# U of even and odd heads as depth-64 products in the two row halves of the array, second sequence's U behind the scores

### What does this kernel compute?

```python
h = layernorm(x) * gamma + beta            # x: 128 x 64 x 128
Q = (h @ Wq)  -> 16 heads of 64
K = (ctx @ Wk), V = (ctx @ Wv)             # ctx: 128 x 64 x 96
attn = softmax(Q K^T, over keys) * 64 ** -0.5
out = x + (attn V).reshape(..., 1024) @ Wo + bo
```

### What was edited?

P^T is kept as two tiles, p_hi and p_lo, each with the even heads of a pair in the lower 64 partitions and the odd heads in the upper 64, as the transposes leave them. So each half of the heads is evicted by one instruction of 128 partitions on ScalarE and one on VectorE, in place of two of 64 partitions on each. The keys' high part stays twice above one another in c_hh, and the low part now too (c_ll; no zeros). U is three depth-64 products for even and three for odd heads of a sequence, issued in turn, even in array rows 0 to 63 and odd in rows 64 to 127, into two banks. A chunk is now a sequence and a parity. Both chunks of the first sequence come before the scores, both of the second right behind them; ScalarE's whole copies are put in a function of their own.

```diff
@@ -159,14 +159,15 @@
         b_lo = sb("b_lo", [P128, QUADS, 3, DQ], F32R)
         c_in = sb("c_in", [P128, GSEQ, DC])
         c_hh = [sb(f"c_hh{i}", [P128, GSEQ, DC], F32R) for i in range(2)]
-        c_l0 = [sb(f"c_l0{i}", [P128, GSEQ, DC], F32R) for i in range(2)]
+        c_ll = [sb(f"c_ll{i}", [P128, GSEQ, DC], F32R) for i in range(2)]
         ct_hi = sb("ct_hi", [DC, GTOK], F32R)
         ct_lo = sb("ct_lo", [DC, GTOK], F32R)
         h_t = [sb(f"h_t{i}", [DQ, GTOK]) for i in range(2)]
         x_in = sb("x_in", [P128, GP, DQ])
         xn = sb("xn", [P128, GP, DQ])
         p_sb = [sb(f"p_sb{i}", [P128, HEADS, NK]) for i in range(2)]
-        p_t = sb("p_t", [P128, HEADS, P128], F32R)
+        p_hi = sb("p_hi", [P128, HP, P128], F32R)
+        p_lo = sb("p_lo", [P128, HP, P128], F32R)
         x_res = [sb(f"x_res{i}", [P128, 2, DQ]) for i in range(2)]
         o_t = sb("o_t", [DQ, DTOK])
         rowmax = sb("rowmax", [P128, HEADS])
@@ -288,16 +288,14 @@
 
             return two_heads(ps_r[:, 4 - 4 * (n % 2), :])
 
-        def pt_half(half, par):
-
-            heads = slice(8 * half + par, 8 * half + 8, 2)
-            return (p_t[0:64, heads, :], p_t[64:128, heads, :],
-                    ps_r[64 * par:64 * par + 64, T_BANK[half], :].rearrange("p (c q) -> p c q", q=P128))
+        def pt_half(p, half):
+
+            return p[:, 4 * half:4 * half + 4, :].rearrange("p c q -> p (c q)")
 
         def u_chunk(u, p, c):
 
-            tok = p % 2 * P128 + c % 2 * 64
-            return u[(p - 2) // 2 % 2][0:DC, 8 * (c // 2):8 * (c // 2) + 8, tok:tok + 64]
+            tok = p % 2 * P128 + c // 2 * 64
+            return u[(p - 2) // 2 % 2][0:DC, c % 2:HEADS:2, tok:tok + 64]
 
         def u_bank(c):
             return ps_r[0:DC, U_BANK[c], :].rearrange("p (h q) -> p h q", q=NQ)
@@ -377,15 +375,13 @@
             pool.wait_ge(ident_zero, 1)
             nc.gpsimd.affine_select(out=ident[:, :], in_=ident[:, :], compare_op=ALU.not_equal, fill=1.0,
                                     base=0, pattern=[[-1, P128]], channel_multiplier=1).then_inc(ident_done, 1)
-            for i in range(2):
-                nc.gpsimd.memset(c_l0[i][:, :, :].bitcast(F32), 0.0).then_inc(zero_done, 1)
 
             def keys_low(it, p, group, buf):
 
                 wait(pool, c_hh_done, it, p, group)
                 wait(pool, ct_done, it, p, group)
-                nc.gpsimd.tensor_tensor(c_l0[buf][0:64, :, :], c_in[0:64, :, :], c_hh[buf][0:64, :, :].bitcast(F32),
-                                        ALU.subtract).then_inc(c_l0_done, 1)
+                nc.gpsimd.tensor_tensor(c_ll[buf][:, :, :], c_in[:, :, :], c_hh[buf][:, :, :].bitcast(F32),
+                                        ALU.subtract).then_inc(c_ll_done, 1)
 
             def norm_root(it, p, group):
                 wait(pool, var_done, it, p, group)
@@ -464,21 +459,22 @@
 
                 if has_u(step_like(it, p)):
                     wait(act, pt_done, it, p, lambda P: u_count(P, 2) + half + 1)
-                    for par in range(2):
-                        high, _, bank = pt_half(half, par)
-                        nc.scalar.activation(high, bank, ACT.Copy).then_inc(pt_hi_done, 1)
+                    nc.scalar.activation(pt_half(p_hi, half), ps_r[:, T_BANK[half], :], ACT.Copy
+                                         ).then_inc(pt_hi_done, 1)
 
             def u_from_bank(it, p, c):
 
                 if has_u(step_like(it, p)):
                     wait(act, u_done, it, p, lambda P: u_count(P, CHUNKS) + c + 1)
                     nc.scalar.activation(u_chunk(u_hi, p, c), u_bank(c), ACT.Copy).then_inc(u_hi_done, 1)
-                    if c >= DVE_CHUNKS:
-                        n = c - DVE_CHUNKS
-
-                        wait(act, u_lo_pool, it, p, lambda P: u_count(P, CHUNKS - DVE_CHUNKS) + n - 1)
-                        nc.scalar.activation(u_all[n][:, :], ps_r[0:DC, U_BANK[c], :], ACT.Copy).then_inc(u_all_done, 1)
-
+
+            def u_whole(it, p, c):
+
+                if has_u(step_like(it, p)):
+                    n = c - DVE_CHUNKS
+
+                    wait(act, u_lo_pool, it, p, lambda P: u_count(P, CHUNKS - DVE_CHUNKS) + n - 1)
+                    nc.scalar.activation(u_all[n][:, :], ps_r[0:DC, U_BANK[c], :], ACT.Copy).then_inc(u_all_done, 1)
 
             for b in range(2):
                 act.wait_ge(w_transposed, 2 + 2 * b)
@@ -542,6 +538,8 @@
                     wait(act, c_in_done, it, p, lambda P: 32 * (P // GP + 2))
                     keys_twice_high((p // GP + 1) % 2)
                 u_from_bank(it, p, 2)
+                u_whole(it, p, 2)
+                u_from_bank(it, p, 3)
                 for n in range(2 if like < EARLY else 0):
                     if (like, n) != (0, 0):
                         second_half(4 * like + 2 + n)
@@ -553,7 +551,7 @@
                     keys_high(it, p, lambda P: P // GP + 3)
                 if has_x(like):
                     queries(it, p, (p // GP + 1) % 2, lambda P: P // GP + 2)
-                u_from_bank(it, p, 3)
+                u_whole(it, p, 3)
 
             run(act, step, last=5)
 
@@ -629,11 +627,9 @@
             def softmax_low(it, p, half):
 
                 if has_u(step_like(it, p)):
-                    for par in range(2):
-                        high, low, bank = pt_half(half, par)
-                        wait(dve, pt_hi_done, it, p, lambda P: u_count(P, 4) + 2 * half + par + 1)
-                        last = nc.vector.tensor_tensor(low, bank, high.bitcast(F32), ALU.subtract)
-                    last.then_inc(pt_lo_done, 1)
+                    wait(dve, pt_hi_done, it, p, lambda P: u_count(P, 2) + half + 1)
+                    nc.vector.tensor_tensor(pt_half(p_lo, half), ps_r[:, T_BANK[half], :],
+                                            pt_half(p_hi, half).bitcast(F32), ALU.subtract).then_inc(pt_lo_done, 1)
 
             def u_low(it, p, c):
 
@@ -847,27 +843,29 @@
                                                p_sb[p % 2][:, heads, :].rearrange("p h k -> p (h k)"), ident[:, :])
                 last.then_inc(pt_done, 1)
 
-            def u_part(it, p, c):
+            def u_pair(it, p, s):
 
                 if not has_u(step_like(it, p)):
                     return
-                s, half = c % 2, c // 2
                 g, seq = (p - 2) // GP % 2, 2 * ((p - 2) % GP) + s
-                if c == 0 and p % GP == 2:
-                    wait(pe, c_l0_done, it, p, lambda P: P // GP + 1)
-                    wait(pe, zero_done, it, p, lambda P: 2)
-                wait(pe, pt_lo_done, it, p, lambda P: u_count(P, 2) + half + 1)
-
-                if c == 0:
+                if s == 0:
+                    if p % GP == 2:
+                        wait(pe, c_ll_done, it, p, lambda P: P // GP + 1)
+                    wait(pe, pt_lo_done, it, p, lambda P: u_count(P + 1, 2))
+
                     wait(pe, u_all_done, it, p, lambda P: u_count(P, CHUNKS - DVE_CHUNKS))
-                elif c == 2 and has_g(step_like(it, p)):
-                    wait(pe, g_out, it, p, lambda P: g_count(P) + 1)
-                elif c == 3:
+                else:
+                    if has_g(step_like(it, p)):
+                        wait(pe, g_out, it, p, lambda P: g_count(P) + 1)
                     wait(pe, u_lo_dve, it, p, lambda P: u_count(P, DVE_CHUNKS) + 1)
-                moving = p_t[:, 8 * half:8 * half + 8, 64 * s:64 * s + 64]
-                nc.tensor.matmul(ps_r[0:DC, U_BANK[c], :], c_hh[g][:, seq, :], moving, start=True, stop=False)
-                nc.tensor.matmul(ps_r[0:DC, U_BANK[c], :], c_l0[g][:, seq, :], moving,
-                                 start=False, stop=True).then_inc(u_done, 1)
+                for keys_part, probs, first, final in ((c_hh, p_hi, True, False), (c_hh, p_lo, False, False),
+                                                       (c_ll, p_hi, False, True)):
+                    for par in range(2):
+                        rows = slice(64 * par, 64 * par + 64)
+                        last = nc.tensor.matmul(ps_r[0:DC, U_BANK[2 * s + par], :], keys_part[g][rows, seq, :],
+                                                probs[rows, :, 64 * s:64 * s + 64], start=first, stop=final)
+                        if final:
+                            last.then_inc(u_done, 1)
 
             def quad_product(q, buf, tok):
 
@@ -931,11 +929,10 @@
                     second_half(2)
                 g_head(it, p, 0)
                 g_head(it, p, 1)
-                u_part(it, p, 0)
-                u_part(it, p, 1)
+                u_pair(it, p, 0)
                 if 0 < like < PAIRS:
                     scores(it, p)
-                u_part(it, p, 2)
+                u_pair(it, p, 1)
                 for n in range(2 if like < EARLY else 0):
                     if (like, n) != (0, 0):
                         second_half(4 * like + 2 + n)
@@ -956,7 +953,6 @@
                     rows(it, p)
                 if has_c(like):
```

(11 more changed lines are left out.)

### What did one profiled run look like?

How to read it: one execution, slowest core, us unless ns; L and a number is a source line. 1 busy time by engine, 2 the same in 40 slices (tenths; PEclk the granted TensorE clock), 3 DMA queues, 4 the chain that set the end, 5 groups by cost and what they waited for, 6 DMA issues and landing times.

```text
span 693.8 us, 12665 instructions
## 1 busy us (share of the span) xinstructions
PE 673.5 (97%) x3900; PEld 485.6 (70%) x3900; DVE 553.9 (80%) x848; ACT 590.8 (85%) x1054; POOL 377.7 (54%) x293
## 2 busy tenths in 40 slices
PE   8998999999999999999999999999999999998877
PEld 7754776776677677667767766766776676676556
DVE  4469788888878888887888888788888878878971
ACT  5679988989888898988889898888989888898762
POOL 2225666475465647556564754656475565645551
PEclk9999999999999999999999999999999999999999
DMA  5104223312322331232333123233312313222222
GB/s 144 55 0 100 51 71 77 84 32 69 91 55 74 76 83 30 68 91 53 76 76 81 33 68 91 51 77 76 77 36 68 91 49 79 61 55 52 63 63 58
DMA packets 97703, 46.59 MB, mean 67 GB/s; under 512 B 21840, under 2 KB 97360, under 8 KB 97680
## 3 DMA queue, kind: packets, MB, share of 16 engines
q1 hardware_dynamic: 97104, 45.76, 27.0%
q10 hardware_dynamic: 576, 0.53, 0.3%
HBM read 16.52 MB, written 4.19 MB: 30 GB/s over the span
## 4 chain that ended last, share of the span: by engine, by line
PE 87%; DVE 8%; ACT 2%; DMA 1%; issue 1%; SPq 0%; POOL 0%; DVEq 0%; POOLq 0%; ACTq 0%
PE ps_s L798 16%; PE ps_r L868 9%; PE ps_r L692 8%; PE ps_r L693 8%; PE ps_r L694 8%; PE ps_r L869 8%; PE ps_r L846 8%; PE ps_o L692 6%; PE ps_o L694 6%; PE ps_o L693 6%; DVE p_t L635 3%; DVE rowsum L653 1%; PE ps_r L699 1%; PE ps_r L911 1%; DVE u_sb L642 1%; PE ps_r L705 1%
## 5 line engine op out<-in xcount | busy, mean ns | idle before, releaser
L414 POOL TENSOR_TENSOR p_sb<-p_sb,rowinv 128x1024 f32<-128x1024 f32 x64 | 121.8, 1903 | 221.2 <-DVE rowinv L657 221.2
L635 DVE TENSOR_TENSOR p_t<-ps_r,p_t 64x512 fp32r<-64x512 f32 x256 | 176.4, 689 | 74.2 <-ACT p_t L469 70.4
L427 POOL TENSOR_TENSOR u_sb<-u_all,u_sb 96x512 fp32r<-96x512 f32 x128 | 163.5, 1288 | 64.8 <-ACT u_all L480 64.7
L475 ACT ACTIVATE u_sb<-ps_r 96x512 fp32r<-96x512 f32 x256 | 145.5, 598 | 40.6 <-PE ps_r L869 39.7
L469 ACT ACTIVATE p_t<-ps_r 64x512 fp32r<-64x512 f32 x256 | 151.9, 593 | 26.7 <-PE ps_r L846 22.0
L460 ACT ACTIVATE g_sb<-ps_r 128x512 f32<-128x512 f32 x240 | 132.2, 599 | 7.8 <-PE ps_r L694 6.4
L798 PE MATMUL ps_s<-g_sb,h_t 128*64 128x512 f32 x512 | 124.0, 605 | 0.4 <-ACT h_t L453 0.4
L692 PE MATMUL ps_o<-u_sb,b_hi 128*128 128x256 f32 (+1 forms) x396 | 117.0, 295 | 0.0
L868 PE MATMUL ps_r<-p_t,c_hh 128*96 128x512 f32 x256 | 110.3, 431 | 5.9 <-DVE p_t L635 5.5
L694 PE MATMUL ps_o<-u_sb,b_lo 128*128 128x256 f32 (+1 forms) x396 | 111.9, 283 | 0.0
L693 PE MATMUL ps_o<-u_sb,b_hi 128*128 128x256 f32 (+1 forms) x396 | 111.6, 282 | 0.0
(11 more groups left out here) (83 smaller groups left out, 917.0 us busy)
## 6 DMA issues: line engine op xcount, KB each, us to landing
u_sb<-u_sb SPq DMA_DIRECT2D x192, 128.0 KB, 2.4
c_in<-in_ctx SPq DMA_DIRECT2D x32, 192.0 KB, 3.4
x_in<-in_x SPq DMA_DIRECT2D x16, 256.0 KB, 2.9
x_res<-in_x SPq DMA_DIRECT2D x32, 128.0 KB, 2.8
out_x<-x_res SPq DMA_DIRECT2D x32, 128.0 KB, 2.3
g_sb<-in_L_xattn_Wq ACTq DMA_DIRECT2D x1, 512.0 KB, 5.8
g_sb<-in_L_xattn_Wo SPq DMA_DIRECT2D x1, 512.0 KB, 8.6
g_sb<-in_L_xattn_Wk SPq DMA_DIRECT2D x1, 384.0 KB, 5.2
```

The source lines that it names most:

```text
L414: nc.gpsimd.tensor_tensor(probs[:, :, :], probs[:, :, :], rowinv[:, :].unsqueeze(2).to_broadcast([P128, HEADS, NK]), ALU.mult).then_inc(p_ ...
L427: nc.gpsimd.tensor_tensor(u_chunk(u_lo, p, c), u_all[n][:, :].rearrange("p (h q) -> p h q", q=NQ), u_chunk(u_hi, p, c).bitcast(F32), ALU.s ...
L475: nc.scalar.activation(u_chunk(u_hi, p, c), u_bank(c), ACT.Copy).then_inc(u_hi_done, 1)
L635: last = nc.vector.tensor_tensor(low, bank, high.bitcast(F32), ALU.subtract)
```

### How fast was the old version?

| | us | share of the span |
|---|---|---|
| time, median | 700.77 | |
| span of the profiled execution | 693.8 | |
| TensorE matmul (PE) busy | 673.5 | 97% |
| TensorE weight load (PEld) busy | 485.6 | 70% |
| VectorE (DVE) busy | 553.9 | 80% |
| ScalarE (ACT) busy | 590.8 | 85% |
| GpSimd (POOL) busy | 377.7 | 54% |

### Faster or slower?

New time over old: 1.0056, so slower.

The changed kernel takes 702.43 us (median of 20 runs, 700.08 to 709.03), the kernel before 700.27 us (20 runs, 694.83 to 703.21). The ratio is 1.0056, with a 95% interval of 1.0033 to 1.0078: about half a per cent slower. The forecast was 684 us.

A forecast was written before the change was run, and what follows sets the result against it. The prediction took TensorE, busy 97% of the span, to bound the kernel. 64 pairs times 0.3 us gave 19 us, less 3 us of waits: 16 us gained, for 684 us, between 662 and 708 us.

The forecast's parts named there:

- short waits at the bank of the second transposes: At the bank of the second transposes, which now follows three U evictions: short waits, together some 3 us over the kernel.
- Row halves that overlap: In U, twelve depth-64 products, six per row half, take six time slots, 1.4 us, 0.47 us less a pair.
- The rival: In U, row halves do not overlap: twelve products cost 2.8 us, 0.93 us more a pair, 760 us; chance of slower 0.22.
- The gain on TensorE: In each pair's U on TensorE: 0.47 us saved, less the added mode changes, leaves 0.2 to 0.3 us a pair.
- two more mode changes: On TensorE, the new order goes in and out of the split array about two more times a pair, 0.1 us each.
- The relief of ScalarE and VectorE: Evictions of transposed probabilities go from four to two per engine: 1.2 us less on ScalarE, 1.4 on VectorE a pair.
- The likeliest case: For the whole kernel: faster by over 0.3%, chance 0.72, with 684 us predicted.

### Why was the prediction wrong?

**The main cause.** The new order brought TensorE back to PSUM bank 0 before that bank was empty. Once each in four steps, the transposed queries and keys go into bank 0, and the next step's transposes of the probabilities need it. Before, the fourth U chunk (0.47 us) stood between; now it stands behind the scores, and ScalarE has it to evict ahead of the G banks (G is the folded weights times the keys) and of the keys. The transposes then wait, 7.0 us in all for the keys' low part and 6.8 us for the queries (before: 0.9 and 1.4 us). With the other half of the transposes, in bank 3, issued first in just these steps, and nothing else changed, the kernel took 686.47 us, 2.2% under the kernel before (702.1 us on the same chip), and the four-step period fell from 41.18 to 40.27 us. With the new order put alone into the kernel before, without row halves, it took 714.49 us, 1.9% more; there the wait was 0.54 us behind queries and 0.31 us behind keys. In the changed kernel it was 0.54 and 0.56 us: the further 0.25 us behind keys is ScalarE, which comes to them 0.23 us later because in row halves both U chunks behind the scores are done at the same time.

**The step that failed.** The prediction looked for short waits at the bank of the second transposes, behind three U evictions, and put all of them at 3 us. That bank caused next to none: of 14.1 us of idle time ahead of the transposes 13.8 went to queries and keys. The wait was at the bank of the first transposes, which the prediction did not look at, and it cost about 0.9 us a period, 12.5 us over the 55 steady steps. In the kernel before, VectorE had emptied that bank of the keys 0.18 us before TensorE came back to it (345.54 against 345.72), and ScalarE had emptied it of the queries 0.15 us before, which is as short as it is where TensorE waits for that copy. So taking 0.47 us of products out from between had to turn into waiting. The forecast had counted where the moved products went, not what they had been covering.

**Row halves that overlap: right.** It was forecast that six even and six odd products take the time of six. Pairs start every 0.23 us, as single products of full depth did. The rival, twelve slots in turn and 760 us, did not come. The Trainium skill, "TensorEngine Tiling (Array Packing)", Key Properties, says that different tiles can load weights and multiply in parallel; the trace agrees, with 0.23 us for two products in two halves.

**The gain on TensorE: right in kind, half in size.** The 0.47 us of saved slots was to shrink to 0.2 to 0.3 us by two more mode changes of 0.1 us each, and the sum took the upper end, 0.3. Steps without queries or keys gained 0.12 us (9.92 to 9.80), so that the mode changes took 0.35 us. A change lengthens the interval before the first product of the new mode and the one behind it, by 0.08 to 0.1 us each; the estimate had counted one of the two. With the second sequence's products put back to the end of the step, which makes one more change of mode, plain steps grew by 0.21 to 0.25 us. The same section of the Trainium skill, "TensorEngine Tiling (Array Packing)", Key Properties, says that a change of the tiling mode drains the engine. The trace shows a delay at each change, 0.31 to 0.33 us between starts in place of 0.23; that the engine was empty then it does not show, since the profile has the last product end just after the next one starts (303.58 and 0.39 us long, against 303.90). At 0.12 us a step, 64 steps give 8 us and not 19. That the kernel with bank 3 first came near the forecast 684 us all the same, at 686.47 us, is luck. Its 55 steady steps were only 3.7 us shorter than in the kernel before (553.06 against 556.78), by the profiled executions; the rest lay where the forecast had counted nothing: 1.7 us up to the fifth pair (44.7 against 46.5), 3.5 us in the last four steps (31.7 against 35.2) and 2.5 us behind the last scores (32.8 against 35.3). With the row halves in the old order, where the further mode change takes back the gain, the kernel took 698.88 us, 0.5% under the kernel before.

**The relief of ScalarE and VectorE: right, and worth little.** Each loses two of four evictions a step, 82 us of ScalarE and 94 us of VectorE in all. In the plain steady steps that bought nothing that shows: the slots saved less the mode changes are the whole 0.12 us. It probably paid in the last four steps, where no G is left to compute and TensorE waits for VectorE's low part of the probabilities: 31.7 us in place of 35.2. The share of the relief in that was not measured alone.

**The likeliest case and its range.** None of the rows that the forecast used stood against faster; what was missing was one look, in the same trace, at the last event before each reuse of a bank. The range, 662 to 708 us, held the time, but on its far side.

### What carries over to other kernels?

Where the busiest engine runs without gaps, work that is moved has also been the cover for somebody's eviction: for each PSUM bank, take from the trace when it was emptied and when it is next written, and subtract the moved work from that slack. Look also at whether the engine that empties the bank gets its earlier work later. In this kernel, work on row halves paid by the slots saved less about 0.2 us for each added change of mode (0.35 us for two, 0.21 to 0.25 for one more), so the pairs of products belong together, and next to work that is split anyway. If a wait for a bank appears, first ask whether another bank's work can go ahead of it; here an exchange of two equal groups, in two steps out of four, took the kernel from 0.6% over the kernel before to 2.2% under it.

### What was not expected of the hardware?

- One more change of the array's mode cost 0.21 to 0.25 us a step (plain steps of 9.81 and 9.80 us against 10.02 and 10.05 us, with the same products); each change shows as two stretched intervals. The weight loads took no longer than before (158 to 162 ns for those of U, against 161 and 162 ns).
- In the profiled execution of the changed kernel the granted clock fell to half, 1.2 in place of 2.4 GHz, near 44 us and came back near 50 us; U's pairs then started 0.42 us apart (47.43 to 47.85). TensorE had stood idle 1.45 us ahead of the first transposes shortly before, but it had done so in the kernel before as well, which kept its full clock there. With the second sequence's products back at the end of the step, the clock was at half from 42 to 53 us.

```profile
42.00:44.00 2.00, 2.00 (x16) 0.93 0.00 0
...
46.00:48.00 2.00, 2.00 (x9) 0.50 0.00 0
...
50.00:52.00 2.00, 2.00 (x12) 0.86 0.00 0
```

These are windows of TensorE alone: length, busy us, granted clock, DMA share, GB/s. Mean clocks of single runs lay between 0.982 and 0.998 for the kernel before on the chip of the experiments and between 0.982 and 0.997 for the changed one. What decides whether the fall comes was not tried.
